# Second attention of a four-layer kernel: row maxima from four heads side by side, two banks to a reduce, maxima rows placed once per batch

## What was changed

The maximum products no longer read the stacks. They read the high f16 halves where the rotation leaves them: `q_own` holds, for each parity of the head, the high half of the queries with the channels of the other parity set to zero (ScalarE copies with a scale of 0 or 1 per partition), so that 32 partitions hold one head's 16 channels and 16 zeros. Four such products, in the four groups of 32 rows, go to four banks of PSUM, one after the other in the program; VectorE reduces two banks in one instruction (128x1024 to 128x2). One set of four is issued per four steps, 10 sets ahead (8 sets are a batch), and waits until the set before is reduced. The maxima of all 8 heads of a batch are transposed at once (32 columns), and one DMA per batch places the rows. The score products have two banks in place of three. There is one more buffer of values, the value projection moves to the batch after next, the steps of the projections and the order of GpSimd's and SyncE's work are moved accordingly. ScalarE has two more copies per batch.

```diff
--- before.py
+++ after.py
@@ -782,16 +782,17 @@
 
     STEPS = 32
     RING = 3
-    AHEAD = 26
+    QUADS = STEPS // 4
+    AHEAD = QUADS + 2
     HG = 4
     MR = 96
     M = 2 * DH1
     NAMES = ["wq1T", "wq1pT", "wk1T", "wk1pT", "wv1T"]
     GROUPS = 2 * B
-    AT_VALUES, AT_OUT = 3, 29
-    AT_TRANSPOSE, AT_ROWS = 2, 4
-    BANKS = 3
-    AT_TILES = {12: 0, 15: 1, 18: 2, 21: 3}
+    AT_MAX = 1
+    AT_TILES = {4: 0, 8: 1, 12: 2, 16: 3, 20: 4}
+    AT_TRANSPOSE, AT_OUT = 25, 30
+    BANKS = 2
     with ExitStack() as ctx:
         sb = lambda n, s, t: ctx.enter_context(nc.sbuf_tensor("a1_" + n, s, t))
         sem = lambda n: semaphores.append(nc.alloc_semaphore(name="a1_" + n)) or semaphores[-1]
...
-        vecs = sb("vecs", [P, 5], F32)
+        vecs = sb("vecs", [P, 7], F32)
...
-        qk_h, qk_l = sb("qk_h", [P, 2, D], F16), sb("qk_l", [P, 2, D], F16)
+        qk_h, qk_l = sb("qk_h", [P, 2, 2, D], F16), sb("qk_l", [P, 2, D], F16)
+        q_own = sb("q_own", [P, 2, 2, D], F16)
...
-        values = sb("values", [P, 2, KD, H, M], F32)
+        values = sb("values", [P, 3, KD, H, M], F32)
...
-        negmax = sb("negmax", [P, 2, KD * HG], F32)
-        max_rows = sb("max_rows", [KD * HG, 2, P], F16)
+        negmax = sb("negmax", [P, 2, H, KD], F32)
+        max_rows = sb("max_rows", [KD * H, 2, P], F16)
...
-        ps_max, ps_st = ps("ps_max", [P, BANKS, D]), ps("ps_st", [P, BANKS, D])
+        ps_max, ps_st = ps("ps_max", [P, HG, D]), ps("ps_st", [P, BANKS, D])
...
@@ -963,16 +965,21 @@
             for m in range(2):
                 rotate(1, m)
                 rotated_lows(1, m)
+            split_inputs(2)
             for n in range(B):
+                if n > 0:
+                    normalise(2 * n - 2)
                 if n + 2 < B:
-                    split_inputs(n + 2)
+                    rotate(n + 2, 0)
+                    rotated_lows(n + 2, 0)
                 if n > 0:
                     normalise(2 * n - 1)
                 if n + 2 < B:
-                    for m in range(2):
-                        rotate(n + 2, m)
-                        rotated_lows(n + 2, m)
-                normalise(2 * n)
+                    rotate(n + 2, 1)
+                    rotated_lows(n + 2, 1)
+                if n + 3 < B:
+                    split_inputs(n + 3)
+            normalise(GROUPS - 2)
             normalise(GROUPS - 1)
 
         @block.tensor
@@ -989,36 +996,29 @@
                                               True, True)
                 last.then_inc(projected, 1)
 
-            def max_product(i):
-                n, g, t, hh = i // STEPS, i // 16, i % 16 // HG, i % HG
-                if i % STEPS == 0:
+            def max_products(i):
+                n, e, t = i // QUADS, i % QUADS // KD, i % KD
+                if i % QUADS == 0:
+                    pe.wait_ge(evac_high, 2 * n + 2)
+                need(pe, maxed, 2 * i)
+                for pair in range(HG):
+                    rows = slice(M * pair, M * pair + M)
+                    last = nc.tensor.matmul(ps_max[:, pair, :], q_own[rows, n % 2, e, P * t:P * t + P], qk_h[rows, n % 2, 1, :], start=True, stop=True)
+                    if pair % 2 == 1:
+                        last.then_inc(max_scores, 1)
+
+            def transpose_maxima(n):
+                pe.wait_ge(maxed, 2 * QUADS * (n + 1))
+                need(pe, maxrow, n)
+                pe.wait_ge(v_sum, min(B, n + 2))
+                nc.tensor.transpose(ps_rows, negmax[:, n % 2, :, :].rearrange("p h t -> p (h t)"), ident32[:, :]).then_inc(tposed, 1)
+
+            def score_product(s):
+                n, g, j, hh = s // STEPS, s // 16, s % 16 // HG, s % HG
+                if s % STEPS == 0:
                     for m in range(2):
                         pe.wait_ge(stacked[m], 48 * (n + 1))
-                need(pe, maxed, i - BANKS + 1)
-                h = HG * (g % 2) + hh
-                nc.tensor.matmul(ps_max[:, i % BANKS, :], q_st[0:MR, n % RING, h, P * t:P * t + P], k_st[0:MR, n % RING, h, :],
-                                 start=True, stop=True).then_inc(max_scores, 1)
-
-            def transpose_maxima(g):
-                n = (g - 1) // 2
-                pe.wait_ge(maxed, 16 * g + 16)
-                need(pe, maxrow, g)
-                if g % 2 == 1:
-                    need(pe, v_sum, min(B, n + 2))
-                    need(pe, residual, n - 1)
-                elif g > 0:
-                    need(pe, rot_step, 4 * min(B, n + 3))
-                nc.tensor.transpose(ps_rows, negmax[:, g % 2, :], ident32[:, :]).then_inc(tposed, 1)
-
-            def max_step(i):
-                max_product(i)
-                if i % 16 == AT_TRANSPOSE and i > 16:
-                    transpose_maxima(i // 16 - 1)
-
-            def score_product(s):
-                n, g, j, hh = s // STEPS, s // 16, s % 16 // HG, s % HG
-                if s % 16 == 0:
-                    pe.wait_ge(rows_in, 16 * (g + 1))
+                    pe.wait_ge(rows_in, 16 * (n + 1))
                 if s == 2 * STEPS:
                     pe.wait_ge(ones_set, 1)
                 need(pe, exped, s - BANKS + 1)
@@ -1034,7 +1034,7 @@
                     pe.wait_ge(v_sum, n + 1)
                 for hh in range(HG):
                     h = HG * (g % 2) + hh
-                    last = nc.tensor.matmul(ps_o[M * hh:M * hh + M, :], values[:, n % 2, j, h, :], probs[:, a % 3, hh, :],
+                    last = nc.tensor.matmul(ps_o[M * hh:M * hh + M, :], values[:, n % 3, j, h, :], probs[:, a % 3, hh, :],
                                             start=j == 0, stop=j == KD - 1)
                 last.then_inc(weighted, 1)
 
...
@@ -1044,37 +1044,36 @@
 
             for t in range(5):
                 project(0, t, first_bank(t))
-            for t in range(4):
+            for t in range(5):
                 if t > 0:
                     pe.wait_ge(rot_step, t)
                 project(1, t, first_bank(5 + t))
+            pe.wait_ge(rot_step, 8)
+            pe.wait_ge(v_sum, 2)
             for i in range(AHEAD):
-                if i == 0:
-                    pe.wait_ge(rot_step, 8)
-                    pe.wait_ge(v_sum, 1)
-                max_step(i)
+                max_products(i)
+                if i == QUADS:
+                    transpose_maxima(0)
             for s in range(STEPS * B):
                 n, r = s // STEPS, s % STEPS
                 score_product(s)
-                if s + AHEAD < STEPS * B:
-                    max_step(s + AHEAD)
-                elif s + AHEAD == STEPS * B + AT_TRANSPOSE:
-                    transpose_maxima(GROUPS - 1)
+                if s % 4 == AT_MAX and s // 4 + AHEAD < QUADS * B:
+                    max_products(s // 4 + AHEAD)
                 if s % HG == 1 and s > HG:
                     weigh_values(s // HG - 1)
-                if r == AT_VALUES and n + 1 < B:
-                    pe.wait_ge(maxrow, 2 * n + 1)
-                    need(pe, residual, n - 1)
-                    project(n + 1, 4, ps_misc[:, :])
                 if r in AT_TILES and n + 2 < B:
                     t = AT_TILES[r]
                     if t == 0:
-                        pe.wait_ge(maxrow, 2 * n + 2)
+                        pe.wait_ge(maxrow, n + 1)
+                        need(pe, residual, n - 1)
                     else:
                         pe.wait_ge(rot_step, 4 * (n + 2) + t)
                     project(n + 2, t, ps_misc[:, :])
+                if r == AT_TRANSPOSE and n + 1 < B:
+                    need(pe, residual, n - 1)
+                    transpose_maxima(n + 1)
                 if r == AT_OUT and n > 0:
-                    pe.wait_ge(maxrow, min(2 * n + 3, GROUPS))
+                    pe.wait_ge(maxrow, min(n + 2, B))
...
@@ -1091,13 +1090,19 @@
 
             def rotated_high(n, m):
                 need(act, rotated, 2 * n + m + 1)
-                need(act, spilled[m], 32 * n)
-                act.activation(qk_h[:, m, :], rot_a[:, m, :], ACT.Copy).then_inc(evac_high, 1)
-
-            def place_maxima(g):
-                n, heads = g // 2, slice(HG * (g % 2), HG * (g % 2) + HG)
-                act.wait_ge(maxrow, g + 1)
-                act.dma_start(q_st[MR:MR + 1, n % RING, heads, :], max_rows[:, g % 2, :]).then_inc(rows_in, 16)
+                need(act, spilled[m], 32 * (n - 1))
+                need(act, max_scores, 2 * QUADS * (n - 1))
+                if m == 0:
+                    for e in range(2):
+                        act.activation(q_own[:, n % 2, e, :], rot_a[:, 0, :], ACT.Copy, scale=vecs[:, 5 + e:6 + e])
+                act.activation(qk_h[:, n % 2, m, :], rot_a[:, m, :], ACT.Copy).then_inc(evac_high, 1)
+
+            def place_maxima(n):
+                act.wait_ge(maxrow, n + 1)
+                need(act, scores, STEPS * (n - RING + 1))
+                if n == 2:
+                    act.wait_ge(ring_set, 1)
```

(123 more changed lines are left out.)

## The computation

```python
def _L1_xattn_ref(x, c, Wq, bq, Wk, bk, Wv, bv, Wo, bo):
    N_HEADS, CHANNELS = 8, 128
    K_CH = CHANNELS // N_HEADS
    ...
    q = split_heads(_proj(x, Wq, bq))
    k = split_heads(_proj(c, Wk, bk))
    v = split_heads(_proj(c, Wv, bv))
    q = _apply_rotary(q_emb, q)
    k = _apply_rotary(k_emb, k)
    scores = jnp.einsum('bhtc,bhsc->bhts', q, k) / math.sqrt(K_CH)
    p_attn = jax.nn.softmax(scores, axis=-1)
    out = jnp.einsum('bhts,bhsc->bhtc', p_attn, v)
    out = out.transpose(0, 1, 3, 2).reshape(b, N_HEADS * K_CH, t_t)
    return _proj(out, Wo, bo)
...
x = x + _L1_xattn_ref(_layernorm(x, axis=-1), ctx_2048, ...)
```

## Where the time went without the edit

| what | value |
| --- | --- |
| time, median of 3 runs | 2341.09 us (2338.83 to 2343.42) |
| profiled execution, its own time | 2344.23 us |
| its span | 2342.4 us, mean granted clock 0.932 |
| busy in the span | PE 2002.7 us (85%), DVE 1519.6 us (65%), ACT 1272.8 us (54%), POOL 1344.5 us (57%) |
| steps of the second attention | first exponential at 1286.6 us, last at 1795.1 us, 512 of them |

### Profiler output for the unedited kernel

One profiled execution on the slowest core, in us unless ns is written; L12 is line 12 of the kernel. 1 busy time (PEld: TensorE's weight loads), 2 busy tenths in 40 slices (PEclk: granted clock), 3 DMA queues, 4 the chain that ended last, 5 costly groups with the idle time before them and its releaser, 6 DMA issues. The chain is left out here.

```text
span 2342.4 us, 35447 instructions
## 1 busy us (share of the span) xinstructions
PE 2002.7 (85%) x12000; PEld 776.3 (33%) x12000; DVE 1519.6 (65%) x2412; ACT 1272.8 (54%) x1901; POOL 1344.5 (57%) x887
## 2 busy tenths in 40 slices
PE   3999999999999966999884898998996539999970
PEld 1222222222222222444441222232321535666640
DVE  5555555555555557676556777877873876777758
ACT  2576666687777554554421665666665424545520
POOL 2687878887888754666704222232321657888850
PEclk8999999999999988999995999999998559999985
DMA  3122222122222047000003133322330236777738
GB/s 104 33 66 74 68 69 65 43 69 74 64 69 60 20 120 204 1 1 1 1 1 78 38 61 63 65 49 57 61 60 13 74 95 192 218 231 219 231 129 344
DMA packets 164968, 204.19 MB, mean 87 GB/s; under 512 B 40892, under 2 KB 112956, under 8 KB 162632
## 3 DMA queue, kind: packets, MB, share of 16 engines
q1 hardware_dynamic: 143832, 163.27, 25.0%
q0 software_dynamic: 15360, 33.60, 4.6%
q10 hardware_dynamic: 5616, 5.32, 0.7%
HBM read 158.75 MB, written 59.85 MB: 93 GB/s over the span
## 5 line engine op out<-in xcount | busy, mean ns | idle before, releaser
L700 DVE TENSOR_REDUCE a_negmax<-a_ps_max 128x2 f32<-128x1024 f32 x256 | 312.1, 1219 | 213.4 <-PE a_ps_max L477 213.4
L1158 DVE TENSOR_REDUCE a_negmax<-a_ps_max 128x1 f32<-128x512 f32 x512 | 328.3, 680 | 104.6 <-PE a_ps_max L999 104.0
L1105 ACT ACTIVATE a_probs<-a_ps_st 128x512 f32<-128x512 f32 x512 | 276.4, 597 | 166.5 <-PE a_ps_st L1026 166.3
L618 ACT ACTIVATE a_probs<-a_ps_st 128x1024 f32<-128x1024 f32 x256 | 262.4, 1025 | 163.9 <-PE a_ps_st L497 163.9
L430 POOL TENSOR_TENSOR a_added_up<-a_added_up,a_probs 128x1024 f32<-128x1024 f32 x128 | 301.7, 2357 | 10.1 <-ACT a_probs L618 7.8
L508 PE MATMUL a_ps_o<-a_probs,a_values 128*64 128x512 f32 x1024 | 276.2, 618 | 0.0
L430 POOL TENSOR_TENSOR a_added_up<-a_probs 128x1024 f32<-128x1024 f32 x64 | 150.5, 2352 | 152.6 <-ACT a_probs L618 152.5
L999 PE MATMUL a_ps_max<-a_k_st,a_q_st 96*128 96x512 f16 x512 | 204.2, 400 | 32.2 <-issue 27.2
L1026 PE MATMUL a_ps_st<-a_q_st,a_k_st 97*128 97x512 f16 x512 | 198.1, 391 | 1.4 <-ACT a_probs L1105 1.3
L43 PE MATMUL s_gu<-s_xT,m_gu_h 128*128 128x384 f16 x768 | 188.5, 328 | 1.9 <-DVE s_xT L2352 1.9
L954 POOL TENSOR_TENSOR a_heads_out<-a_plain,a_inverse 128x512 f32<-128x512 f32 x32 | 40.8, 1275 | 252.3 <-DMA a_inverse<-a_dram_inverse 252.3
(11 more groups left out here) (451 smaller groups left out, 4378.7 us busy)
## 6 DMA issues: line engine op xcount, KB each, us to landing
m_raw<-in_guT SPq DMA_DIRECT2D x32, 768.0 KB, 4.8
m_y_tok<-f_nothing SPq DMA_DIRECT2D x16, 1024.0 KB, 10.1
c_yg<-m_y_tok SPq DMA_DIRECT2D x16, 1024.0 KB, 8.0
a_inverse<-a_dram_inverse SPq DMA_DIRECT2D x124, 128.0 KB, 3.0
a_ctx_in<-in_ctx SPq DMA_DIRECT2D x32, 256.0 KB, 3.2
a_w_raw<-in_wgT SPq DMA_DIRECT2D x32, 256.0 KB, 3.0
a_w_raw<-in_wuT SPq DMA_DIRECT2D x32, 256.0 KB, 3.1
a_w_raw<-in_wdT SPq DMA_DIRECT2D x32, 256.0 KB, 2.8
```

The costliest lines, as they stand in the source:

```text
L618: act.activation(probs[:, s % RING, :, :], ps_st[:, :, :], ACT.Exp).then_inc(exped, 1)
L700: dve.tensor_reduce(negmax[:, v % 2, :, i % KD], ps_max[:, :, :], AX.X, ALU.max, negate=True).then_inc(maxed, 1)
L1105: act.activation(probs[:, s // HG % 3, s % HG, :], ps_st[:, s % BANKS, :], ACT.Exp, scale=DH1 ** -0.5).then_inc(exped, 1)
L1158: dve.tensor_reduce(negmax[:, g % 2, at:at + 1], ps_max[:, i % BANKS, :], AX.X, ALU.max, negate=True).then_inc(maxed, 1)
```

## Expected

TensorE was taken to bind, in program order. A batch 3.7 us shorter over 15 batches gave 55 us, less 10 for the lead-in, plus 5 for fewer transposes and a lighter tail: 2291 us, range 2258 to 2325.

## On the chip

New time over old: 1.0152, so slower.

The kernel after took 2377.57 us (2374.77 to 2377.6, 3 runs) against 2341.09 us before: a ratio of 1.0152 (95% interval 1.0129 to 1.0175), 36.5 us slower. The forecast was 2291 us.

The account below looks back on a forecast made before the run.

Parts of the forecast that it names:

- the single set of banks: Maxima hold all four banks, so the next set waits for the last reduce: 0.4 us VectorE idle a set, 3 us a batch.
- Two score banks: With two score banks ScalarE's exponentials wait behind the value products, 1.1 us each; a batch was taken as 28.3 us.
- TensorE's load per batch: Maxima products side by side take 8 x 0.54 = 4.3 us off TensorE's 28.8 us busy a batch, leaving 24.5.
- The lead-in: Before the first rows, 16 reduces of twice the size with TensorE round trips, about 8 x 2.8 = 22 us: 10 us later.
- Four products of 32 rows: In the maxima, four products start together: a set costs about 0.3 us in place of 4 x 0.21 = 0.84.
- VectorE's reduces: 16 reduces of 1024 elements cost up to 19.5 us a batch, against 19.3 for 32 before; VectorE gains little.
- The way named to the other side: Four products run one after another, coarser waits cost 1 us a batch, longer lead-in: 2365 us; chance of slower 0.08.

## Afterwards

### Why the prediction was wrong

The forecast was 2291 us, 50 us faster; measured were 2377.6 us, 36.5 us slower.

**The main cause: a wait in VectorE's program order that reaches TensorE.** The new schedule gives the maxima four banks in one set, and the next set waits until all are reduced. Once per batch the residual addition stands between the two reduces of a set, and waits for the output projection (28.0 us in 12 batches, 2.3 us each); TensorE then stands 1.40 us ahead of the next set, with value products and scores behind it, and ScalarE is idle for 2.5 to 3.2 us. With only the residual addition moved behind the reduces the kernel took 2334.4 us, 43.2 us less and 0.2% faster than before, so this order alone turned a small gain into the loss. The first four steps of a batch fell from 5.15 to 3.68 us, 20.6 us over 14 batches. The rest, an estimate of about 24 us, went with the clock: the granted clock in the middle of the loop was 0.93, against 0.99 over the loop with the residual moved. Steps 24 to 27 of a batch took 5.3 us at a granted clock of 0.67 and 4.1 us at 1.00, the latter as with the residual moved. Over the whole kernel the mean granted clock was 0.920 to 0.924 in all three runs after the change and 0.932 to 0.937 in all ten with the residual addition moved. That the order changes the clock is shown by this pair of kernels; how it does is not.

The Trainium skill, "TensorE: Matmul & The Clock Gate", section "A second HAM failure mode: psum-queue depth-cycling", describes a kernel in which TensorE idles briefly between groups of matmuls and its clock swings between the two levels, 1.2 and 2.4 GHz. The trace agrees for this kernel, whose clock swings though no wait of TensorE in a batch is longer than 1.40 us. But with the set of maximum products moved as well as the residual addition, TensorE waited 1.54 us once per batch and the granted clock was 1.00, so a brief wait alone does not bring the lower level.

**The step that failed.** The prediction named the single set of banks, and priced it as 0.4 us of VectorE's idle time a set, partly filled by other work. That size was about right: VectorE stood 41.7 us ahead of the reduces of 128 sets, 0.33 us each. The sum had no term for the opposite direction: TensorE waiting for a late reduce, with value products and scores behind it, which is 1.47 us a batch and what goes with it at the clock, 44.2 us of the loop. It failed where VectorE's other work stands between the reduces of a set.

**Two score banks were under-priced.** The prediction took 28.3 us a batch, 3.7 less than before for 4.3 less of TensorE, so 0.6 us a batch for the single set and the lost score bank together. With the residual addition moved a batch was 30.8 us. With half of the maxima left out, a third score bank took a batch from 29.9 to 26.4 us and the kernel from 2312.6 to 2261.7 us: 3.5 us a batch for the bank. With all maxima there is no room for a third bank, so its worth there is not shown. TensorE's load per batch fell nearly as forecast, but the length of four steps is then set by turns: two scores, an exponential, the next score. In the kernel before, two banks in place of three cost only 13.0 us, where TensorE had its whole load. Against the forecast the loop of 528.5 us was 75 us long: 44.2 went with the order on VectorE, and most of the other 31 is the score banks'.

**The lead-in was forecast at 10 us and measured at 14.9 us.** The maxima of eight heads come before the first rows instead of those of four. A set took 3.06 us rather than the 2.8 us of the forecast, as VectorE waits 0.70 us for each round trip while TensorE is at the lower clock (matmuls of 0.61 us, a granted clock of 0.50). The first reduce of a ninth set, 1.23 us, also stands ahead of the rows in VectorE's order, and the forecast did not count it.

**What was right.** Four products of 32 rows do run side by side: 0.32 us from the first start to the next instruction, where four in a row took 0.84. The Trainium skill, "TensorE: Matmul & The Clock Gate", section "Why this matters for your kernels", gives 3.07 times for four such products; this trace has 0.84 / 0.32 = 2.6 times. VectorE's reduces cost 1.18 us each in pairs, 18.9 us a batch against 19.3, as forecast. TensorE's busy time over the stage fell by 30.7 us, where 8 x 0.54 us a batch had been 69 us; at the granted clock of 0.99, with the residual addition moved, it fell by 61.9 us (461.5 to 399.7). Engines had less to do, and the order between them cost more. The way named to the other side, products that run one after the other (2365 us), did not happen; the slower result came another way, which the prediction did not name.

### What to carry to other kernels

When a change takes work off the bounding engine of a pipeline in program order, count again how many buffers each hand-over has: the banks here (one fewer for scores, and one set instead of a ring for maxima) went against 4.3 us of TensorE a batch: a third score bank was worth 3.5 us a batch with half of the maxima, and the late hand-over of the set 44.2 us over the loop. For every producer that waits for a whole set to be drained, read the drainer's program between its first and last instruction of the set, and put nothing there that waits for that same producer. What counts is the place between the two, not how late the work is in the program: with both edits the residual addition came behind one set's reduces and between those of the next, and the first four steps of a batch went back from 3.68 to 4.22 us. Then sum a steady stretch and the stretch around the batch's end apart, since here one late hand-over a batch, with the clock that went with it, undid all the gain of the others.

### What the hardware showed that was not expected

In the kernel after, TensorE waited 1.40 us once a batch for a late reduce and 1.05 us once for an exponential, and was busy for 81% of a stretch of the loop (297.7 of 366 us); the granted clock was 0.93. With the residual addition moved the 1.40 us wait was gone, the busy share over the loop was 82% (399.7 of 485 us), and the clock 0.99. With the set of maximum products moved too, TensorE waited 1.54 us once a batch, and the same stretch as in after had a clock of 1.00:

```profile
1334.00:1700.00 366.00, 309.01 (x1897) 84.52 (x1895) 300.02 (x327) 267.28 (x484) 116.69 (x97) 1.00 0.29 64
```

So the length of the longest wait does not tell the kernels apart. In after the lower level did not come right behind the wait but most often some 25 steps later: in 10 of 16 batches it fell on steps 24 to 27. What brings it stays open.

VectorE's normalisation (a tensor-scalar of 128x512 f32 in SBUF) took 0.54 us in every batch of before and 1.16 us in all 13 of after's loop, where it starts while GpSimd's subtraction for the keys is running and shares 0.88 us with it:

```profile
1525.22 1.16 POOL L951 TENSOR_TENSOR a_qk_l<-a_rot_a,a_qk_h 128x512 f16<-128x512 f32 x1 [2.34 <-ACT a_qk_h L1098]
...
1525.49 1.16 DVE L1143 TENSOR_SCALAR a_xn<-x_all,mv,rstd 128x512 f32<-128x512 f32 x1
1526.58 1.21 DVE L1164 TENSOR_REDUCE a_negmax<-a_ps_max 128x2 f32<-128x1024 f32 x1
...
1527.93 0.40 PE L1006 MATMUL a_ps_max<-a_qk_h,a_q_own 32*128 32x512 f16 x4 [0.73 <-DVE a_negmax L1164]
```

It too stands between two reduces of a set, and TensorE waits 0.73 us for the second. The Trainium skill, "SBUF — State Buffer", section "SBUF: two separate sides", says that the two engines share a pair of ports, which for some kinds of VectorE instruction the one that starts first holds for its whole instruction while the other is blocked; the trace agrees, as the normalisation ends 0.27 us after GpSimd's instruction in all 13. Once, in the kernel with the set moved, it started 0.09 us ahead of GpSimd's and took 1.52 us all the same, so the starts in the trace do not tell which of the two holds the ports.

Having the normalisation between two reduces costs about 0.8 us a batch: with the residual addition moved, steps 24 to 27 took 4.12 us, but 3.32 us in batch 13, which has no normalisation, and 3.32 us with half of the maxima left out, where a set has one reduce. By this estimate some 10 us over 13 batches could be had by moving it; that was not tried.
